# Local attention scores as four 64x64 array tiles, undoubled keys and a new two-row order, in an eight-core adaLN block

## The chip, the cores and the metric

The kernel runs on the eight cores of one Trainium2 chip. Each core works on its own two batch rows, and no core talks to another. The metric is device time in microseconds of the slowest core; the profile is one execution, taken on the slowest core. TensorE appears in it as PE (matmuls) and PEld (weight loads), VectorE as DVE, ScalarE as ACT, GpSimd as POOL, and the engine that issues DMAs as SP.

## The reference

Sixteen rows of 512 tokens by 128 channels pass through a modulated block. First a segmented attention with a recurrent memory (here "A half"), then a two-layer feed-forward transformer (here "F half"). All is float32.

```python
h = _layernorm(x) * (1 + ca) + sa
x = x + ga * _L0_attn_ref(h, Wq, Wk, Wv, Wout, betas)      # A half: 16 heads, 8 segments of 64
h = _layernorm(x) * (1 + cb) + sb
x = x + gb * _L0_ffn_ref(h, ...)                           # F half: 2 layers, 8 heads of 64
```

In each F layer the change touches the local attention: windows of 64 queries look at their own window and the one before it.

```python
q, k, v = split(shift_token(x) @ wqkv)      # 3 x 512 columns
q = rotary(l2norm(q) * qs);  k = rotary(l2norm(k) * ksc)
sim = einsum('bhwid,bhwjd->bhwij', bq, bk)  # bk: window w-1 and window w, 128 keys
attn = softmax(where(mask, -max, sim))      # 64 queries x 128 keys per head and window
out = einsum('bhwij,bhwjd->bhwid', attn, bv)
x = x + out @ wo                            # then layernorm, w1, gelu gate, w2
```

## The kernel before

Each core holds two rows, b = 0 and 1. The row is 4 tiles (t or i, 0 to 3) of 128 tokens, two windows each. The F half of a row runs 2 layers (l) of: project q, k, v for a tile (`f_project`, L689); multiply by the rotary tables on POOL (`f_rotate`, L1536, L1539, and for q the sum through the helper at L467); lengths and a reciprocal square root on DVE (`f_lengths` L1054 and L1060; `rsqrt` L872, L878, L882, L887, ten small instructions in a chain); scale (`f_scale`, L1088); transpose (`f_turn` on PE, L699); copy out of PSUM (`f_turn` on ACT, through the `copy` helper at L1266); scores (`f_scores`, L715); mask and maximum (`f_softmax`, L1101, L1105); exponential (`f_exp`, L1417); transpose (`f_open`, L726); times values (`f_read` on PE, L739) and division (`f_read` on DVE, L1115, L1118). After the four tiles come the tail of the layer: output projection (L757), layer norm, W1 (L778), gelu (L1437), W2 (L786).

Scores. Two heads (a pair, `hp`, 0 to 3) lie one above the other on the 128 partitions of FQT, the queries. The contraction is over 64 channels only, so the keys are kept in FKD with two copies per pair: in copy 0 the lower 64 partitions hold the even head and the upper are zero, in copy 1 the reverse. One matmul with a stationary 128x64 (queries of a pair, one window) and a moving 128x256 (both copies of 128 keys) then gives both heads. Its output goes to partitions 0 to 63 or 64 to 127 by the window's parity `wp`, so two matmuls lie in two column halves of the array. `f_scores` is called twice per tile, once for each half of the heads (k = 0: heads 0 to 3, k = 1: heads 4 to 7), each filling one PSUM bank with four matmuls. A float32 matmul shows as two MATMUL and two LDWEIGHTS records. The zero halves come from `f_clear` on POOL (L1524), once per row after the A half; FKD lies in memory that the A half uses. ACT fills the halves with two copies of 64 partitions each per tile (`f_turn` on ACT).

Banks. Each row owns four PSUM banks in the F half, handed out in a ring by `f_order`. A tile's tensor takes the bank used four tensors earlier, and waits until that was read. For tile i > 0 the scores S(i,0) take the bank of PT(i-1,1), and S(i,1) that of O(i-1,1), which DVE reads in the second `f_read` of tile i-1.

Order. Each engine runs in program order. A row's steps are a generator per engine, and strings (PE_TURNS, DVE_TURNS, ACT_TURNS, POOL_TURNS, SP_TURNS) written out by hand say which row takes its next step: `in_turns` walks them. In the strings of before, row 0 leads. Counted in steps of the DVE string, row 1 reaches the same point about 30 steps after row 0 through the A half (25 to 38), 17 to 41 later through layer 0, and 7 at the last tiles of layer 1.

Of the kernel before, what the change touches and what calls it, by code (L numbers as in the profile page):

```python
# [27 lines left out]
P = 128  # L28
CORES = 8
ROWS, T, D = 16, 512, 128  # L30
# [29 lines left out]
def half_rows(half):  # L60
    return slice(half * 64, half * 64 + 64)
# [85 lines left out]
def f_order():  # L147
# [22 lines left out]
    "01001101010010110101")  # L170
PE_TURNS = (
    "0100001111000000001100011000111000001000111000010110001011000110001110011111001111000101000111100011"
    "1000001100111001110111000111000110001110001100111000110001111000110000011100110011100011000110001111"
    "1011110011000111010000111000011010111101111111101001010001110011010010001100100011101010010100111001"
    "1100011100111001101010010110110100010101010111011110000000100010011111100100110101010100010100011111"
    "10001010010110011111110001001111001100110101010101001001011011010110100000010111111011")
DVE_TURNS = (
    "0100000000100000000001001010010010001111110111100111000011110111011000010000000100000111110100010000"
    "0111111111111111110111111001100000000000010000010000101111000000001011111111110111111100000011111011"
    "1010000100010010000000111100100010000111111111111110110000000000101011010111100000010101010111111111"  # L180
    "1111000000000111101011100001011010101010110000000000011001111101011101111101010101011010010010000000"
    "0001111011011111111111101001001010101010000000000000101010111111101011111010111110101100111100110000"
    "0010100000001010001111111111101011100000000110000100000111010101010101010000000111101010101100000001"
    "1111111111011001100010101010111010010010000000011111111111111110101111110000001010000000000101101110"
    "10101010101111111111101010101100110011001100000000000000110111111011111101101001110111")
ACT_TURNS = (
    "0100000000110000101000001111000000111100111110100011100001110000011011100010111101001111100111100010"
    "1010000000101100001011111000011111000010111110111100010000101101000011100010111110001111101111011110"
    "0001000000111001111001011000001100011111101100010000110011010111110110001100101111000010101111110000"
    "0000010110000011111010100010001101100111111110010000010100111111100111011000101110101010000111011100"  # L190
    "0111")
POOL_TURNS = (
    "01001001011000010011111100001001110110001001110110010010110011100101100111000000111101100101110011")


def adaln_block(nc, x, wq, wkv, wout, betas, wqkv, qsc, ksc, wo, lng, lnb, w1, b1, w2, b2, c, wmod,
                ident_d, sel_e_d, mask_d, rot_d, out):
    with ExitStack() as ctx:
# [83 lines left out]
        FKD = of_row("f", HP, 2, WIN + T)  # L282
# [201 lines left out]
        def _(pe):  # L484
# [219 lines left out]
            def f_scores(b, l, n):  # L704

                i, k = n // 2, n % 2
                yield

                pe.wait_ge(*s_fqT.of(b, l * NT + i + 1))
                pe.wait_ge(*s_fkT.of(b, l * NT + i + 1))  # L710
                pe.wait_ge(*f_free(b, "S", l, i, k))
                for hl in range(2):
                    for wp in range(2):
                        w, hp = 2 * i + wp, 2 * k + hl
                        last = mm(f_bank(b, "S", l, i, k)[half_rows(wp), hl * 256:(hl + 1) * 256],  # L715
                                  FQT[b][:, hp, w * WIN:(w + 1) * WIN], FKD[b][:, hp, :, w * WIN:w * WIN + 2 * WIN],
                                  start=True, stop=True)
                last.then_inc(f_ready[b], 1)
# [908 lines left out]
```

## Time and profile before

| | |
|---|---|
| time, median of 3 | 525.38 us (524.66 to 530.3) |
| profiled execution, span of the slowest core | 516.4 us |
| spans of the eight cores | 513.7 to 516.4 us |
| PE busy | 402.3 us (78%) |
| DVE busy | 396.5 us (77%) |
| ACT busy | 294.0 us (57%) |
| POOL busy | 188.8 us (37%) |
| score matmuls (L715) | 256 records, 35.9 us |
| key copies of 64 partitions by 512 (ACT) | 32, 18.8 us |
| memset of FKD (POOL) | 2, 7.9 us |

Busy time is the sum over the span and does not say what sets the end. The A half ends at about 215 us for row 0 and 238 us for row 1; the F half fills the rest. In the rows, the number after x is how many records were merged, and the bracket gives idle time of the engine just before and what ended it.

### The profile page before, as it was taken

How to read it: one execution, taken by the hardware profiler on the slowest of the kernel's cores; microseconds unless marked ns; L12 is line 12 of the kernel's file. 1: busy time of each engine (PE TensorE's matmuls, PEld its weight loads, DVE VectorE, ACT ScalarE, POOL GpSimd, SP SyncE). 2: the span in 40 equal slices, each digit the busy share in tenths (PEclk: the TensorE clock that was granted, in tenths of full speed). 3: DMA queues.
4: the chain of work that ended last, by engine and by line, in shares of the span. 5: the costliest groups of instructions: out<-in, count | busy, mean ns of one | idle time of the engine just before them, and what ended most of it. 6: DMA issues, size and time to landing. Idle time of an engine off the chain costs nothing.

```text
span 516.4 us, 10029 instructions; the slowest of 8 cores (513.7 to 516.4 us)
## 1 busy us (share of the span) xinstructions
PE 402.3 (78%) x3572; PEld 284.9 (55%) x3572; DVE 396.5 (77%) x1011; ACT 294.0 (57%) x665; POOL 188.8 (37%) x175
## 2 busy tenths in 40 slices
PE   2797989899889988746376877788878597678885
PEld 2686878688777776633134445553333444465432
DVE  5848687766377767987879999964877799996673
ACT  1296896766687767404257956752328585567221
POOL 8011231733141515448396563000339664420000
PEclk9998999999899999968597998998989798789999
DMA  7770000000000000000001100000010100000001
GB/s 199 219 208 2 1 1 2 2 3 1 1 2 2 1 2 1 2 2 21 21 21 43 32 2 12 1 2 0 12 31 22 43 21 12 12 1 1 2 0 41
DMA packets 9872, 12.94 MB, mean 25 GB/s; under 512 B 2912, under 2 KB 6624, under 8 KB 9696
## 3 DMA queue, kind: packets, MB, share of 16 engines
q1 hardware_dynamic: 9824, 12.30, 9.1%
q8 instruction: 29, 0.48, 0.4%
q14 instruction: 19, 0.16, 0.1%
HBM read 8.05 MB, written 0.52 MB: 17 GB/s over the span
## 4 chain that ended last, share of the span: by engine, by line
DVE 29%; PE 18%; issue 7%; ACT 4%; POOL 1%; DVEq 0%; POOLq 0%; ACTq 0%
DVE rs L872 3%; PE bank L757 3%; DVE rt L878 3%; PE bank L689 3%; PE bank L778 3%; DVE rowmem L1101 3%; DVE rs L887 2%; DVE var L1054 2%; DVE rt L882 2%; DVE rowmem L467 2%; ACT WKV L1417 2%; PE bank L786 2%; PE bank L715 1%; DVE fmax L1105 1%; ACT rowmem L1266 1%
## 5 line engine op out<-in xcount | busy, mean ns | idle before, releaser
L1266 ACT ACTIVATE rowmem<-bank 64x256 f32<-64x256 f32 (+2 forms) x334 | 158.5, 487 | 101.9 <-PE bank L650 29.5
L1536 POOL TENSOR_TENSOR rowmem<-rowmem,ROT 128x512 f32<-128x512 f32 x32 | 41.1, 1285 | 76.9 <-ACT rowmem L1266 76.9
L1514 POOL TENSOR_TENSOR rowmem<-rowmem 128x256 f32<-128x256 f32 x28 | 22.6, 823 | 97.5 <-DVE rowmem L1010 97.5
L1502 POOL TENSOR_TENSOR rowmem<-rowmem,KEEP 128x1040 f32<-128x1040 f32 x16 | 38.2, 2396 | 50.8 <-ACT rowmem L1266 35.6
L689 PE MATMUL bank<-WQKV,rowmem 128*128 128x512 f32 x96 | 51.2, 660 | 5.5 <-DVE rowmem L1046 5.5
L1417 ACT ACTIVATE WKV<-rowmem,fmax 128x128 f32<-128x128 f32 x128 | 40.7, 392 | 20.8 <-DVE fmax L1105 20.7
L599 PE MATMUL bank<-rowmem 128*64 128x130 f32 x480 | 35.1, 286 | 11.6 <-DVE rowmem L995 5.6
L715 PE MATMUL bank<-rowmem 128*64 128x256 f32 x256 | 35.9, 410 | 8.2 <-issue 4.6
L1539 POOL TENSOR_TENSOR rowmem<-rowmem,ROT 128x512 f32<-128x512 f32 x32 | 40.7, 1273 | 0.0
L467 POOL TENSOR_TENSOR WQ<-rowmem 128x256 f32<-128x256 f32 x32 | 23.6, 759 | 40.4 <-PE bank L699 40.1
L599 PEld LDWEIGHTS bank<-rowmem 128*64 128x64 f32 x480 | 26.7, 139 | 17.7 <-DVE rowmem L995 7.1
L995 DVE TENSOR_TENSOR rowmem<-bank,rowmem 64x256 f32<-64x256 f32 x56 | 23.6, 422 | 15.9 <-ACT rowmem L1266 15.3
L521 PE MATMUL bank<-rowmem,WKV 128*128 128x128 f32 x256 | 33.5, 285 | 0.3
L521 PEld LDWEIGHTS bank<-rowmem,WKV 128*128 128x128 f32 x256 | 30.9, 197 | 2.6 <-issue 1.4
L689 PEld LDWEIGHTS bank<-WQKV,rowmem 128*128 128x128 f32 x96 | 17.6, 204 | 25.0 <-issue 20.2
L715 PEld LDWEIGHTS bank<-rowmem 128*64 128x64 f32 x256 | 18.1, 143 | 22.4 <-issue 17.8
L726 PE MATMUL bank<-ID,WKV 128*128 128x128 f32 x128 | 22.8, 308 | 9.7 <-ACT WKV L1417 7.8
L1054 DVE TENSOR_REDUCE var<-rowmem 128x8 f32<-128x512 f32 x32 | 20.8, 677 | 9.8 <-ACT rowmem L1379 9.8
L1266 ACT ACTIVATE WKV<-bank 128x512 f32<-128x512 f32 x32 | 18.9, 593 | 16.6 <-PE bank L726 16.6
L739 PEld LDWEIGHTS bank<-rowmem,WKV 128*64 128x64 f32 x512 | 20.7, 154 | 13.3 <-ACT WKV L1266 9.1
L739 PE MATMUL bank<-rowmem,WKV 128*64 128x65 f32 x512 | 24.1, 243 | 4.6 <-ACT WKV L1266 4.6
L1101 DVE TENSOR_TENSOR rowmem<-MASK,bank 128x512 f32<-128x512 f32 x32 | 21.7, 679 | 6.6 <-PE bank L715 6.4
(127 smaller groups left out, 882.6 us busy)
## 6 DMA issues: line engine op xcount, KB each, us to landing
rowmem<-rowmem SPq DMA_DIRECT2D x28, 130.0 KB, 2.3
WQKV<-in_wqkv SPq DMA_DIRECT2D x1, 1536.0 KB, 8.9
WKV<-in_wkv SPq DMA_DIRECT2D x1, 1024.0 KB, 11.7
ROT<-in_rot_d SPq DMA_DIRECT2D x2, 512.0 KB, 10.3
W<-in_w SPq DMA_DIRECT2D x1, 682.0 KB, 6.8
X<-in_x SPq DMA_DIRECT2D x2, 256.0 KB, 5.1
WQ<-in_wq SPq DMA_DIRECT2D x1, 512.0 KB, 8.5
WOUT<-in_wout SPq DMA_DIRECT2D x1, 512.0 KB, 4.3
```

The costliest lines, as they stand in the source:

```text
L467: return tensor_tensor(normed[b][w][:, :, mine], qka[b][:, w, :, mine], qkb[b][:, w, :, other], ALU.add)
L521: last = mm(a_bank(b, "kv", g, k)[:, cl * cols:(cl + 1) * cols], WKV[:, KVC * k + cl, :], hT[b][:, g * NPG:(g + 1) * NPG, :, :].rearrange( ...
L599: last = mm(a_bank(b, name, n, k)[half_rows(p2), jl * VW:(jl + 1) * VW], weights[:, hh, :], values[:, hh, :], start=True, stop=True)
L689: mm(f_bank(b, *name)[:, :], hsT[b][:, t * P:(t + 1) * P], WQKV[:, l, w * INNER:(w + 1) * INNER], start=True, stop=True).then_inc(f_ready[ ...
L715: last = mm(f_bank(b, "S", l, i, k)[half_rows(wp), hl * 256:(hl + 1) * 256], FQT[b][:, hp, w * WIN:(w + 1) * WIN], FKD[b][:, hp, :, w * WI ...
L739: last = mm(f_bank(b, "O", l, i, k)[half_rows(wp), hp * (DH + 1):(hp + 1) * (DH + 1)], PTf[b][:, hp, wp * 64:wp * 64 + 64], v[:, i, 4 * k ...
L1101: v.tensor_tensor(Sm[s % 2][b], mask, f_bank(b, "S", l, i, k)[:, :].rearrange("p (a t) -> p a t", a=4), ALU.subtract)\
L1266: return f(o, i, ACT.Copy)
L1417: last = f(Pf[b][:, h, :], Sm[s % 2][b][:, h, :], ACT.Exp, scale=-1.0, bias=fmax[b][:, s % 2, h:h + 1])
L1502: g_.tensor_tensor(VG[b][:, :, :], VD[b][:, m * HH:(m + 1) * HH, :], KEEP[:, :, :], ALU.mult).then_inc(s_vg[b], 1)
L1536: g_.tensor_tensor(qka[b][:, w, :, :], qk[b][:, w, :, :], ROT[:, l, 2 * w, t, :].unsqueeze(1).broadcast_to([P, LH, DH]), ALU.mult)\
L1539: g_.tensor_tensor(qkb[b][:, w, :, :], qk[b][:, w, :, :], ROT[:, l, 2 * w + 1, t, :].unsqueeze(1).broadcast_to([P, LH, DH]), ALU.mult)\
```

## The change

1. `f_scores` is one step per tile. Stationary operands are 64x64 (one head's queries of one window: 64 channels by 64 queries), moving ones 64x128. The four combinations of head parity (`par`, which rows of the array) and window parity (`wp`, which columns) are four tiles of the array. Each parity writes a bank of its own: bank 0 now holds heads 0, 2, 4, 6 and bank 1 heads 1, 3, 5, 7. Both banks must be free before the first matmul.
2. The keys are FK, a single copy without zero halves; ACT fills a tile of them with one 128x512 copy.
3. POOL clears only the 64 columns ahead of the first window (4 x 64 per partition, in place of 4608).
4. The value head (`2 * hp + k`) and the place of the output heads (`k:LH:2`) follow the new split of heads.
5. All five turn strings are new. PE_TURNS has 470 steps in place of 486; the others are as long as before. In the new DVE string the two rows run side by side: the gap between the rows at a like point is at most 13 steps in the A half and at most 5 from the first scores on. The string changes row 520 times in 786 steps (309 before).

```diff
-        FKD = of_row("f", HP, 2, WIN + T)
+        FK = of_row("f", HP, WIN + T)
@@ f_scores
-                pe.wait_ge(*f_free(b, "S", l, i, k))
-                for hl in range(2):
-                    for wp in range(2):
-                        w, hp = 2 * i + wp, 2 * k + hl
-                        last = mm(f_bank(b, "S", l, i, k)[half_rows(wp), hl * 256:(hl + 1) * 256],
-                                  FQT[b][:, hp, w * WIN:(w + 1) * WIN], FKD[b][:, hp, :, w * WIN:w * WIN + 2 * WIN],
-                                  start=True, stop=True)
-                last.then_inc(f_ready[b], 1)
+                for par in range(2):
+                    pe.wait_ge(*f_free(b, "S", l, i, par))
+                for hp in range(HP):
+                    for par in range(2):
+                        for wp in range(2):
+                            w = 2 * i + wp
+                            last = mm(f_bank(b, "S", l, i, par)[half_rows(wp), hp * 2 * WIN:(hp + 1) * 2 * WIN],
+                                      FQT[b][half_rows(par), hp, w * WIN:(w + 1) * WIN],
+                                      FK[b][half_rows(par), hp, w * WIN:w * WIN + 2 * WIN],
+                                      start=True, stop=True)
+                        if hp == HP - 1:
+                            last.then_inc(f_ready[b], 1)
@@ f_read on PE and on DVE
-                                  PTf[b][:, hp, wp * 64:wp * 64 + 64], v[:, i, 4 * k + hp, :], start=True, stop=True)
+                                  PTf[b][:, hp, wp * 64:wp * 64 + 64], v[:, i, 2 * hp + k, :], start=True, stop=True)
-                v.tensor_tensor(on[b][:, 4 * k:4 * k + 4, :], o[:, :, 0:DH],
+                v.tensor_tensor(on[b][:, k:LH:2, :], o[:, :, 0:DH],
@@ the row's order on PE
-                        yield from f_scores(b, l, 2 * i)
-                        yield from f_scores(b, l, 2 * i + 1)
+                        yield from f_scores(b, l, i)
@@ f_turn on ACT
-                for par in range(2):
-                    last = copy(FKD[b][half_rows(par), :, par, WIN + t * P:WIN + (t + 1) * P],
-                                f_bank(b, "qkT", l, t, 1)[half_rows(par), :].rearrange("p (a t) -> p a t", a=HP))
-                last.then_inc(s_fkT[b], 1)
+                copy(FK[b][:, :, WIN + t * P:WIN + (t + 1) * P],
+                     f_bank(b, "qkT", l, t, 1)[:, :].rearrange("p (a t) -> p a t", a=HP)).then_inc(s_fkT[b], 1)
@@ f_clear on POOL
-                g_.memset(FKD[b][:, :, :, :], 0.0).then_inc(s_zero[b], 1)
+                g_.memset(FK[b][:, :, 0:WIN], 0.0).then_inc(s_zero[b], 1)
```

The strings themselves are left out here; what the prediction says of them is counted from them.

## Rows read from the trace of the kernel before

**Rows 1.** The page: span; busy time; PE's busy tenths in 40 slices of 12.9 us.
```profile
span 516.4 us, 10029 instructions; the slowest of 8 cores (513.7 to 516.4 us)
...
PE 402.3 (78%) x3572; PEld 284.9 (55%) x3572; DVE 396.5 (77%) x1011; ACT 294.0 (57%) x665; POOL 188.8 (37%) x175
...
PE   2797989899889988746376877788878597678885
```

**Rows 2.** Stretches: start:end, length, busy of each engine, PE clock, DMA share, GB/s.
```profile
213.00:262.00 49.00, 27.55 (x161) 16.45 (x158) 38.47 (x99) 15.45 (x30) 28.22 (x27) 0.76 0.05 11
262.00:340.00 78.00, 59.08 (x508) 37.21 (x507) 74.56 (x175) 52.31 (x122) 37.09 (x35) 0.93 0.08 19
340.00:400.00 60.00, 49.45 (x178) 22.86 (x174) 41.66 (x110) 26.25 (x49) 21.27 (x20) 0.94 0.06 14
400.00:460.00 60.00, 42.97 (x336) 28.81 (x334) 55.84 (x128) 37.46 (x87) 30.84 (x29) 0.85 0.08 19
480.00:516.40 36.40, 27.21 (x94) 12.06 (x92) 22.07 (x72) 6.00 (x8) 0.00 (x0) 0.97 0.05 15
```

**Rows 3.** Timeline, 213 to 262 us: start, duration, engine, line, operation.
```profile
218.99 4.40 DVE L872 TENSOR_SCALAR rs<-var 128x4 int32<-128x4 int32 x1
219.43 3.93 POOL L1524 MEMSET rowmem<- 128x4608 f32 x1
226.27 2.00 PE L599 MATMUL bank<-rowmem 128*64 128x130 f32 x16 [5.13 <-DVE rowmem L995]
...
239.27 3.93 POOL L1524 MEMSET rowmem<- 128x4608 f32 x1
240.23 7.88 DVE L872 TENSOR_SCALAR rs<-var 128x4 int32<-128x4 int32 x1
...
251.09 1.11 PE L675 MATMUL bank<-ID,rowmem 128*128 128x128 f32 x4 [10.69 <-DVE rowmem L907]
```

**Rows 4.** Groups by form, POOL: count, busy, mean ns, idle before.
```profile
L467 POOL TENSOR_TENSOR WQ<-rowmem 128x256 f32<-128x256 f32 x32 | 23.6, 759 | 40.4 <-PE bank L699 40.1
...
L1521 POOL MEMSET rowmem<- 64x512 f32 x2 | 1.0, 517 | 0.0
```

**Rows 5.** Timeline: one step each of L551, L715 and L739 on PE.
```profile
59.83 0.65 PE L551 MATMUL bank<-rowmem,SELE 128*32 128x128 f32 x16
262.79 1.08 PE L715 MATMUL bank<-rowmem 128*64 128x256 f32 x8
302.62 0.69 PE L739 MATMUL bank<-rowmem,WKV 128*64 128x65 f32 x16
```

**Rows 6.** The chain that ended last, pieces with scores: start, duration.
```profile
337.62 1.08 PE bank L715 x8
339.29 1.01 PE bank L715 x8
...
473.81 1.04 PE bank L715 x8
```

**Rows 7.** Waits, 250 to 516 us: in total, times, longest.
```profile
DVE rowmem L1101 <- PE bank L715: 6.4, 6, 2.0
PE bank L715 <- DVE rowmem L1118: 3.3, 2, 2.3
```

**Rows 8.** Groups by form: ACT's key copies, two DVE groups.
```profile
L1266 ACT ACTIVATE rowmem<-bank 64x512 f32<-64x512 f32 x32 | 18.8, 588 | 1.8 <-PE bank L699 1.6
L878 DVE TENSOR_TENSOR rt<-rs 128x16 f32<-128x16 f32 x48 | 21.9, 457 | 0.8
L1118 DVE TENSOR_TENSOR rowmem<-bank,recO 128x256 f32<-128x256 f32 x32 | 13.4, 421 | 0.5
```

**Rows 9.** Timeline, 302 to 312 us: DVE's small steps beside POOL.
```profile
309.03 1.28 POOL L1539 TENSOR_TENSOR rowmem<-rowmem,ROT 128x512 f32<-128x512 f32 x1
309.15 1.20 DVE L878 TENSOR_TENSOR rt<-rs 128x16 f32<-128x16 f32 x1
310.80 0.17 DVE L878 TENSOR_TENSOR rt<-rs 128x16 f32<-128x16 f32 x1
```

More of the change, by code:

```diff
@@ L169 @@
 SP_TURNS = (
-    "01001101010010110101")
+    "10100101100110101010")
 PE_TURNS = (
[L172 to L175, printed above, removed]
@@ L186 @@
-ACT_TURNS = (
[L187 to L191, printed above, removed]
+    "0110011010001110101000011100011100110010100111010001110000110111001001110011000110110010100110100001"
@@ new lines @@
+    "0110110011110000011111000011011101101011001111000011100101011011001010011101100011010000110100010011"
+    "0001101100101001101001101110011110011011000001001101010110110001000111001110011010110001011100001110"
+    "1110010101001110100100010101001001101011010100010101111100101010101110000101101001101101010100010110"
+    "1000101010110010110110010011010011010011001101010101000101011011101010")
+DVE_TURNS = (
+    "0100110010011100001100010010011101111010100101000010111111010101000011101000101001010010010000101111"
+    "1111110010001000101011111110110101100100111101011010101001101101011010000001011110101101000000010101"
+    "0001011010001010010101011010110110111110010101110111000100000100000000010110101010110111111010110110"
+    "1010101010110001110010100100110100010011110101010101001101110010101011001000101100111011001001010101"
+    "0101001111010101010100110101001111010010001010101010100001101101010100010110101100110011001100110011"
+    "0101010101101010101010101000110110101100011011010101010101100001010101010111011011000101010101010110"
+    "1010010101010100100100110110001011011010101010110110010010010100011001110100101100111010101010101101"
+    "00001010101010010111001100110011010100110011001010101010110101010101000111011010110010")
@@ L192 @@
+ACT_TURNS = (
+    "1010001110100001100010101110000111110100011001011110010010110100011101000001111101001101010010110011"
+    "1010000111110010111101001101100000011011100011111000010000110100001110100001111100010011111110000101"
+    "0100101000110000101111110101110001010110101001010111010101101100001100110110100001010100100111010011"
+    "1010010010010011101011101011010111001100010010011001001101010011001100111001010101001101000110110100"
+    "1011")
 POOL_TURNS = (
-    "01001001011000010011111100001001110110001001110110010010110011100101100111000000111101100101110011")
+    "10101000110100011010011101111000110010110010100101010101101010110100110100101001110100110001001011")
@@ L702, in f_turn, with f_scores @@
                     last.then_inc(f_ready[b], 1)
[L704 to L706 removed]
+            def f_scores(b, l, i):
                 yield
```

9 lines of the change are left out of this document (removed).

## The prediction

> **What bounds the kernel now.** I read the page first. Neither PE nor DVE is busy all the time: 402 and 397 us of 516 [rows 1]. That alone says only that the limit changes along the way, so the page's slices come next. PE shows 7 to 9 tenths in every slice from the second to the sixteenth (13 to 206 us), which is the A half; then it falls to 7, 4, 6, 3. The change does not touch any instruction of the A half, only the order of its steps.
>
> The stretches of the F half come third [rows 2]. In 262 to 340 us DVE is busy 74.6 of 78 us, in 400 to 460 us 55.8 of 60: the attention stages belong to DVE, and time saved on PE or ACT there comes through only where DVE waits for it. The places where DVE is not full are the seam between the halves (38.5 of 49 us, with PE at 27.6), the tail of layer 0 (41.7 of 60) and the tail of layer 1 (22.1 of 36.4).
>
> Fourth is the timeline of the seam, since a busy DVE need not be a working one. One DVE instruction on 128x4 elements takes 4.40 us and another 7.88 us [rows 3]. The same line with its small neighbours takes 0.17 us when it is alone [rows 9]. Beside each stands POOL's memset of FKD, 3.93 us. The first DVE instruction ends as the memset ends (218.99 + 4.40 = 223.39; 219.43 + 3.93 = 223.36). The second began 1 us into the other memset and stayed until POOL's four rotations behind it were through, at 248.11. PE then has gaps of 5.13 and 10.69 us, both ended by DVE. So the memset is work on the path, though it runs on the least busy engine.
>
> The waits come last. DVE waits for scores 6 times, 6.4 us in all [rows 7]. The chain passes through seven score pieces, 7.3 us; four of them are two pairs, both banks of one tile behind each other [rows 6].
>
> **The memset.** 4608 columns become 256. The nearest row is 512 columns on 64 partitions, 0.52 us [rows 4]; half of its columns give 0.26 by proportion. I take 0.35. Each row of the batch saves 3.93 - 0.35 = 3.6 us, the two 7.2 us. Behind the first memset nothing else on POOL holds DVE; the rotations behind the second were ready (they ran back to back), so they move up by the same 3.6. Bounds: 0 if DVE is somewhere else when the memset runs in the new order, 7.4 if the memset is at 0.26. I take 7.2, since the norm's small steps follow the same event (the last A result) that releases the memset, in either order.
>
> **The scores on PE.** Before, a bank costs 8 records of 256 columns, 1.08 us, twice per tile [rows 5]. After, a tile has 32 records of 128 columns. No row shows 64-row tiles. What they cost is bounded by three rows. L551 uses four column tiles of 32 with 128 columns each: 16 records in 0.65 us, and L739 gets 16 records with 64-wide loads through in 0.69. If four tiles of 64x64 run together as L551's do, 32 records are eight rounds. L715's four rounds of 256 columns took 1.08, so 1.08 - 0.65 = 0.43 us is four rounds of 128, 0.22 us is the tail, and eight rounds with it are 1.08 us for both banks. If only the two column halves overlap, it is about 2, as now. If nothing overlaps, 3.6 to 4.3 us. I take 1.08, as L551 is the nearest: four tiles, same columns. That takes 16 x 1.08 = 17 us off PE, but of the path only the second member of each pair: two pairs on the chain, 2 x 1.0 = 2.0 us. A lone bank was there after 1.08 us and now is after about 1.0, since both banks finish together: nothing. With two overlapping only, a lone bank comes 1 us later, three on the chain, +3 in place of -2; with none, 3 x 2.5 + 2 x 1.5 = +10 us.
>
> Between a full-row step and the new one the array changes its form. The step of L739 at 302.62 us (two column tiles) stands behind one form and ahead of another and shows 0.69 us, hardly more than its stream [rows 5]. The Trainium skill (TensorEngine Tiling (Array Packing), Key Properties) says that changing the tiling mode drains TensorE. By that rule each of the 16 score steps would pay for two drains; with the tail of 0.22 us each this is an estimated 7 us of PE and about 1 us of the path, and the sum would end 1 us higher.
>
> **The key copy on ACT.** Two copies of 588 ns become one of the same length [rows 8]: ACT sheds 9.4 us. While DVE is full this hides behind it. It shows where transposes, copies and scores follow each other with DVE waiting; I count two such places (the first scores at the seam and the last tiles), 2 x 0.6 = 1.2 us. Bounds 0 and 3.
>
> **The new wait.** Scores of tile i now need O(i-1,1)'s bank before either half, so PE cannot start them until DVE's second `f_read` of tile i-1 is done. Behind the waiting matmul, PE holds the projection of tile i+2 and the other row's steps. Before, the first bank could be filled earlier, and DVE had 1 to 13 steps of the other row between that read and its next `f_softmax`. In the new string it has 1 to 4; at each of the six tile boundaries the leading row has only the other row's last read, 0.42 + 0.17 = 0.6 us [rows 8, 9], against 1.08 us of scores. DVE then stands for 0.5 us: 6 x 0.5 = 3.0 us. Two such stalls exist already, 3.3 us, the longest 2.3 [rows 7], so up to 6 x 2.3 = 14 is possible, and 0 if the copies of the keys end later anyway.
>
> **The order.** Before, row 1 is some 30 DVE steps behind; one row's small steps alternate with the other's large ones. Afterwards both rows are at the same stage. I find reasons on both sides (rivals 1 and 2) and take 0 beyond the 3.0 above.
>
> **The sum.** 516.4 - 7.2 - 2.0 - 1.2 + 3.0 = 509.0 us for the span. The median of the runs lies 525.4 - 516.4 = 9.0 us above the span of the profiled execution, so 518.0 us. Division by 525.38 gives 1.4% less time.
>
> **Rival 1: the side-by-side order closes the seam.** PE's gaps there are 15.8 us and I counted 7.2 of them. If two rows entering the F half together let the second row's transposes and projections fill the rest, 8.6 us more are saved: 509.4 us. For it: PE is busy 27.6 of 49 us there [rows 2]. Against it: both rows then want the same engine at the same time.
>
> **Rival 2, the other sign: small DVE steps of both rows behind POOL.** DVE's two-input steps stall while POOL rotates: L878 takes 1.20 us beside L1539 and 0.17 alone [rows 9]. Its 48 instances average 457 ns [rows 8], that is 0.29 x 48 = 14 us lost already. In the new string the twenty small steps of both rows stand one behind the other, and POOL has both rows' rotations, 2 x (4 x 1.28 + 2 x 0.76) = 13.3 us [rows 4, 9], in one burst. If L878 averages 0.80 us, it costs 0.34 x 48 = 16.5 us more: 534.5 us. It decides from about 12.7 us, an average of 0.72. For it: DVE is the bound of that stage, so each stall counts. Against it: the rotations of a tile need ACT's copies of it, and may fall under the softmax, which in that place showed no such stall.
>
> **Rival 3: the gains are hidden anyway.** If the first-row memset in the new order runs while DVE reads PSUM, and pairs of scores are behind a full DVE, 5 of the 10.4 us remain, and the wait takes 3: about 523 to 526 us. For it: DVE at 96% in 262 to 340 us.
>
> **Rival 4: the four tiles do not overlap.** +10 in place of -2: 530 us at worst, 523 with half overlap. Against it: four column tiles do overlap [rows 5].
>
> **How the numbers follow.** My forecast (513 to 523 us) 0.40; rival 1 0.22; rival 2 0.18; rival 3 0.14; rival 4 0.06. A run of this kernel tells about 1% from no change, so the borders are 520.1 and 530.6. Faster: 0.25 of the forecast's 0.40, rival 1 whole, 0.04 of rival 3: 0.51. Slower: rival 2, 0.18. Within 1%: the rest, 0.31. The range: below 505 lies 0.04 (more than the seam), above 531 some 0.14 of rival 2. So 505 to 531.
>
> **What the next profile would show.** L1524 at about 0.35 us and no L872 above 2.5 us. The new score matmul (line 716 or near) with 512 records, 32 in 1.1 us; if it takes 2.1 or 4, the tiles overlap by half or not at all. 16 copies of 128x512 in place of 32 of 64x512. DVE waits for scores about twelve times, briefly; waits of 2 us would break the term of 3.0. L878's mean near 457 ns; above 720 rival 2 holds. The first scores ahead of 250 us in place of 260.7 us for both rows would speak for rival 1. The forecast is wrong above all if DVE's busy time in the attention stages moves by over 10 us either way without any of its instructions having changed.

## The result, and the profile after

| | before | changed |
|---|---|---|
| time, median (runs) | 526.89 us (524.66 to 530.3; 5) | 533.48 us (533.36 to 534.73; 5) |
| ratio, 95% interval | | 1.0153 [1.0105, 1.0201] |
| span of the profiled execution | 516.4 us | 531.6 us |
| PE / DVE / ACT / POOL busy | [rows 1] | 429.7 / 337.5 / 282.1 / 179.3 us |

I had forecast 518.0 us, 1.4% less. The kernel became 1.5% slower, and 533.5 us lies outside the range of 505 to 531.

The page of the changed kernel, its span, its busy times, PE's granted clock in 40 slices and the chain of waits by engine:

```profile
span 531.6 us, 10525 instructions; the slowest of 8 cores (521.8 to 531.6 us)
PE 429.7 (81%) x3828; PEld 318.8 (60%) x3828; DVE 337.5 (63%) x1011; ACT 282.1 (53%) x649; POOL 179.3 (34%) x175
PEclk9988888888888898996766787785787697788677
PE 55%; DVE 18%; ACT 15%; issue 10%; DMA 1%; POOL 0%; SPq 0%; ACTq 0%; DVEq 0%; POOLq 0%
```

PE's busy time went up by 27 us, although the change shortens its score steps; DVE's went down by 59 although the diff changes only where one group of its instructions writes; and the chain runs through PE for 55% of the span. (In the page of before it ran through DVE for 29% and through PE for 18%, but there it was followed back only to 208 us, so the two are not like for like.) The clock line holds the explanation of the first. The slices from the third to the fourteenth lie in the A half, whose instructions nobody changed, and all of them read 8. In the page of before the same slices read 9, but for two:

```profile
PEclk9998999999899999968597998998989798789999
```

By stretches of the span, the changed kernel on its slowest core (columns: stretch, its length, busy time and records of PE, weight load, DVE, ACT and POOL, the granted clock, the DMA share and GB/s):

```profile
20.00:25.00 5.00, 5.00 (x82) 5.00 (x80) 3.89 (x3) 1.73 (x4) 0.00 (x0) 1.00 1.01 344
25.00:30.00 5.00, 5.00 (x56) 4.81 (x52) 0.00 (x0) 4.40 (x10) 0.00 (x0) 0.86 0.77 209
30.00:35.00 5.00, 5.00 (x39) 5.00 (x39) 4.21 (x9) 3.67 (x9) 0.00 (x0) 0.81 0.82 208
...
60.00:187.00 127.00, 118.27 (x1308) 105.52 (x1305) 78.10 (x200) 80.38 (x191) 40.01 (x36) 0.81 0.01 2
180.00:185.00 5.00, 5.00 (x53) 4.79 (x50) 1.56 (x7) 2.42 (x6) 2.23 (x4) 0.81 0.01 3
185.00:190.00 5.00, 5.00 (x41) 5.00 (x41) 0.65 (x2) 1.87 (x6) 0.00 (x0) 0.86 0.00 0
190.00:195.00 5.00, 5.00 (x46) 5.00 (x46) 3.80 (x10) 4.62 (x13) 0.00 (x0) 1.00 0.00 0
262.00:340.00 78.00, 61.70 (x610) 43.14 (x608) 58.46 (x185) 49.12 (x113) 44.44 (x43) 0.73 0.11 25
400.00:460.00 60.00, 45.20 (x441) 31.26 (x439) 45.49 (x137) 39.04 (x87) 39.45 (x38) 0.78 0.14 32
```

and the long stretch of the A half in the kernel before:

```profile
60.00:187.00 127.00, 113.89 (x1402) 97.64 (x1395) 88.58 (x216) 89.61 (x214) 43.83 (x36) 0.99 0.01 2
```

At about 26 us the clock falls from 1.00 to 0.81 of full speed, stays there for some 160 us, and is back at 1.00 at about 189 us. This is neither of the two levels of 1.2 and 2.4 GHz (0.50 and 1.00), but a steady value in between. All eight cores of this execution have it. Compared with before, PE is busy 4.4 us more in those 127 us and leaves 94 fewer matmul records. That is one half of the story; the runs below show on which chips it happens, what changes how often it happens and what it costs. What starts it stays open.

The rows that the prediction had asked for, of the changed kernel. A step of scores on PE (timeline), the memset of the seam, a small DVE step and the mask step that waits for the scores (lines, forms apart: count, busy us and mean ns, idle before), and the same wait in the list of waits (total, times, longest):

```profile
320.46 1.29 PE L716 MATMUL bank<-rowmem 64*64 64x128 f32 x32 [0.21 <-issue]
```

```profile
L1524 POOL MEMSET rowmem<- 128x256 f32 x2 | 0.6, 304 | 0.0
```

```profile
L880 DVE TENSOR_TENSOR rt<-rs 128x16 f32<-128x16 f32 x48 | 7.4, 170 | 0.0
L1103 DVE TENSOR_TENSOR rowmem<-MASK,bank 128x512 f32<-128x512 f32 x32 | 21.6, 682 | 22.5 <-PE bank L716 22.5
```

```profile
DVE rowmem L1103 <- PE bank L716: 22.5, 11, 4.7
```

The scores stand in 1.29 us here, at a clock of 0.81. The memset takes 0.30. L880 (L878 before) averages 170 ns against 457 [rows 8]. The waits for scores come 11 times instead of 6, and cost 22.5 us instead of 6.4 [rows 7].

On the offset between a time and a span: wherever both are on record, a time is 1.7 to 1.9 us above the slowest core's span (533.4 for 531.6). So before's profiled execution of 516.4 us is one of about 518.2 us. The 9.0 us that I added were no fixed overhead. The spans and clocks of before's recorded runs are not on record, but in the experiments many of its executions have a lowered clock on some of their cores, and the profiled one has not; that its recorded runs were of this kind is an inference. One more word on reading the tables: a median is taken over all runs, a ratio from those alone in which neither die was disturbed against the other, so that a ratio is not the quotient of two medians.

### The profile page after: what moved, and what is told of

The parts are those of the page before. It is cut to its first block, busy times and chain, and to the rows that moved or that the text cites. A ratio compares the mean times of both kernels' runs of the same rounds, so it can differ in the third digit from the quotient of the medians.

```text
span 531.6 us, 10525 instructions; the slowest of 8 cores (521.8 to 531.6 us)
## 1 busy us (share of the span) xinstructions
PE 429.7 (81%) x3828; PEld 318.8 (60%) x3828; DVE 337.5 (63%) x1011; ACT 282.1 (53%) x649; POOL 179.3 (34%) x175
## 4 chain that ended last, share of the span: by engine, by line
PE 55%; DVE 18%; ACT 15%; issue 10%; DMA 1%; POOL 0%; SPq 0%; ACTq 0%; DVEq 0%; POOLq 0%
PE bank L521 6%; PE bank L781 5%; PE bank L689 5%; ACT rowmem L1268 5%; PE bank L699 4%; PE bank L599 4%; PE bank L659 4%; PE bank L716 3%; ACT WKV L1417 3%; PE bank L507 3%; PE bank L760 3%; PE bank L742 3%; PE bank L729 3%; PE bank L789 2%; PE bank L639 2%
## 5 line engine op out<-in xcount | busy, mean ns | idle before, releaser
L1268 ACT ACTIVATE rowmem<-bank 64x256 f32<-64x256 f32 (+1 forms) x318 | 147.3, 483 | 114.1 <-PE bank L650 33.6
L689 PE MATMUL bank<-WQKV,rowmem 128*128 128x512 f32 x96 | 53.8, 716 | 0.8 <-DVE rowmem L1048 0.8
L599 PE MATMUL bank<-rowmem 128*64 128x130 f32 x480 | 37.1, 303 | 6.5 <-DVE rowmem L1012 3.1
L476 DVE COPY rowmem<-bank 128x512 f32<-128x512 f32 x16 | 11.1, 691 | 43.8 <-PE bank L659 33.7
L689 PEld LDWEIGHTS bank<-WQKV,rowmem 128*128 128x128 f32 x96 | 21.0, 228 | 28.3 <-issue 26.6
L599 PEld LDWEIGHTS bank<-rowmem 128*64 128x64 f32 x480 | 30.1, 150 | 11.4 <-DVE rowmem L1012 4.7
L1103 DVE TENSOR_TENSOR rowmem<-MASK,bank 128x512 f32<-128x512 f32 x32 | 21.6, 682 | 22.5 <-PE bank L716 22.5
L521 PE MATMUL bank<-rowmem,WKV 128*128 128x128 f32 x256 | 35.5, 305 | 0.0
L521 PEld LDWEIGHTS bank<-rowmem,WKV 128*128 128x128 f32 x256 | 34.3, 219 | 0.4 <-issue 0.2
L729 PE MATMUL bank<-ID,WKV 128*128 128x128 f32 x128 | 25.7, 341 | 10.4 <-ACT WKV L1417 10.0
L742 PE MATMUL bank<-rowmem,WKV 128*64 128x65 f32 x512 | 24.6, 255 | 9.9 <-ACT WKV L1268 9.8
L781 PE MATMUL bank<-rowmem,W 128*128 128x512 f32 (+1 forms) x48 | 29.5, 779 | 1.8 <-DVE rowmem L1138 1.8
L729 PEld LDWEIGHTS bank<-ID,WKV 128*128 128x128 f32 x128 | 17.8, 169 | 18.0 <-ACT WKV L1417 14.3
L536 PE MATMUL bank<-ID,rowmem 128*128 128x128 f32 x128 | 21.3, 304 | 7.9 <-DVE rowmem L941 7.0
```

The costliest lines, as they stand in the source:

```text
L521: last = mm(a_bank(b, "kv", g, k)[:, cl * cols:(cl + 1) * cols], WKV[:, KVC * k + cl, :], hT[b][:, g * NPG:(g + 1) * NPG, :, :].rearrange( ...
L599: last = mm(a_bank(b, name, n, k)[half_rows(p2), jl * VW:(jl + 1) * VW], weights[:, hh, :], values[:, hh, :], start=True, stop=True)
L689: mm(f_bank(b, *name)[:, :], hsT[b][:, t * P:(t + 1) * P], WQKV[:, l, w * INNER:(w + 1) * INNER], start=True, stop=True).then_inc(f_ready[ ...
L729: last = nc.tensor.transpose(f_bank(b, "PT", l, i, k)[:, h * P:(h + 1) * P], Pf[b][:, h, :], ID[:, :])
L742: last = mm(f_bank(b, "O", l, i, k)[half_rows(wp), hp * (DH + 1):(hp + 1) * (DH + 1)], PTf[b][:, hp, wp * 64:wp * 64 + 64], v[:, i, 2 * hp ...
L781: mm(f_bank(b, name, l, k)[0:n, :], W1[:, l, off + o:off + o + n], lnT[b][:, :], start=True, stop=True)\
```

## The experiments

Fourteen runs on four chips, called W, X, Y and Z here. The recorded times were taken apart from them, on a chip that behaves like Z. Ratios are always against the kernel before on the same chip. The first runs ask which part of the change does what.

### 1. The changed instructions in the old order (W)

```diff
-    "0110011010001110101000011100011100110010100111010001110000110111001001110011000110110010100110100001"
+    "0100001111000000001100011000111000001000111000010110001011000110001110011111001111000101000111100011"
```

and so on for the strings of all five engines (of PE's two old score turns per tile the first is kept).

> The changed kernel in every instruction, but with the row order of before (all five strings; of PE's two score turns per tile the first is kept). Theory C (the new order brings the granted PE clock down to 0.81 in the A half, and that costs the time): clock 1.00 in 60 to 180 us, and the costed savings show: 512 to 520 us. Theory L (side-by-side rows in the F half make new waits, the clock matters little): the same 512 to 520. Theory T (the four-tile scores, the shared banks or the single keys are what costs): no better than 527, up to 535.

Measured: 516.71 us (514.79 to 520.42), ratio 0.9887 [0.9842, 0.9931]. By this ratio the instructions alone make the kernel faster by 1.1%. About half of that is the base: on W, 10 of before's 13 executions have a pair of cores with a mean clock under 0.895. The cores at 0.895 or more span 512.85 us here (median of 70) and 515.9 in before (74), which is 0.6%. Its seam (timeline):

```profile
219.36 0.77 DVE L874 TENSOR_SCALAR rs<-var 128x4 int32<-128x4 int32 x1
219.80 0.30 POOL L1524 MEMSET rowmem<- 128x256 f32 x1
223.01 0.66 PE L599 MATMUL bank<-rowmem 128*64 128x130 f32 x8 [1.50 <-DVE rowmem L997]
225.45 1.12 PE L675 MATMUL bank<-ID,rowmem 128*128 128x128 f32 x4 [0.91 <-DVE rowmem L909]
```

The 4.40 us instruction of [rows 3] is a 0.77 us one, and PE's gap of 5.13 us ahead of L599 is 1.50. The gap of 10.69 us ahead of the second row's transposes is still 7.76, and they begin at 245.25 us in place of 251.09. The first scores follow at 254.8 us, 5.9 earlier than before, yet the span of 515.1 us is only 1.3 shorter: most of what the seam gives is lost behind it. Waits for scores are 8.0 us in 5 times, against 6.4 before [rows 7], and PE's waits for DVE's read of the shared bank 5.1 us against 3.3. The shared bank thus adds under 2 us of either wait in the old order.

### 2. The old instructions in the new order (W)

The reverse: the kernel before with the new strings, where each score turn of PE becomes two.

> The kernel of before in every instruction, but in the new row order (each score turn of PE doubled). Theories C and L: slower than the changed kernel by what the edit saves, 538 to 548 us; C adds that the clock is 0.81 from about 28 to 187 us. Theory T: close to the kernel of before, 522 to 530 us.

Measured: 528.98 us, ratio 1.0148 [1.0066, 1.0231]. The A half is at a clock of 0.99, so what is seen is the order itself. The wait for scores, in the list of waits:

```profile
DVE rowmem L1101 <- PE bank L715: 30.1, 16, 5.3
```

With the old tiles it is longer than with the new ones. So it is the side-by-side order that makes DVE stand for the scores, and not the pair's common start; the quick tiles pay part of it back. The time lies in the range of theory T, though experiment 1 has spoken against T; theories C and L had both put it at 538 us or more.

### 3. A half in the old order, F half in the new (W)

The same kind of edit: for each engine the steps of the A half stand in before's order, and behind them those of the F half in the new one.

> The changed kernel; each engine takes the A half's steps in the order of before and the F half's in the new order (row 0's F half waits for row 1's A half). Theory C: clock back at 1.00 in the A half, 518 to 526 us. Theory L: the F half keeps its waits, 530 to 536 us.

Measured: 512.39 us, ratio 0.9826 [0.9703, 0.995]; on this chip 0.8% under experiment 1, and below both ranges expected. The intervals of the two ratios overlap, the executions hardly do (509.8 to 514.9 us against 514.8 to 520.4). So the new order is worth something in the F half once the tiles are quick.

### 4. The changed kernel with zero data in the A half (W)

```diff
-                                    MOD[:, b, 1:2], MOD[:, b, 0:1], ALU.mult, ALU.add).then_inc(s_hT[b], 1)
+                                    0.0, 0.0, ALU.mult, ALU.add).then_inc(s_hT[b], 1)
```

> The changed kernel, but the A half's input after the norm is multiplied by zero, so queries, keys and values of the A half are zero; the same instructions in the same order. If the clock falls with the current that the operands draw, it stays at 1.00 in the A half and the time is 512 to 524 us; that is what the order is worth at full clock. If it falls with how busy PE is, whatever it multiplies, it is 0.81 again and the time 531 to 536 us.

Measured: 513.11 us, ratio 0.9866 [0.9716, 1.0017]. By itself this says little, since the unaltered changed kernel has no run on this chip to stand beside it.

### 5. The changed kernel, unaltered, twice more (X, Y)

> The changed kernel unaltered, beside the kernel of before on one chip. The old-structure kernel in the new order kept its clock at 0.99 in 60 to 187 us, so it is open whether the 0.81 of the changed kernel's profile belongs to the order. Theory C (the order of the A half, with these tiles, brings the clock down): 0.81 again, 531 to 535 us. Theory D (that fall came from outside the kernel, in those runs): clock 0.95 to 1.00 in the A half and 513 to 522 us.

> The changed kernel unaltered, on whatever chip this call gets. If the chip is one that lowers the clock for it, 0.81 in the A half and 531 to 536 us, as in the first measurement (533.5); if not, clock near 1.00 and 510 to 516 us (511.7 in the second).

Measured: 511.73 us (511.42 to 513.66), ratio 0.9868 [0.9848, 0.9889] on X; 514.74 us, ratio 0.9879 [0.9799, 0.9959] on Y. The very kernel that was 1.5% slower is 1.3% faster here. The page and two stretches of the run on X:

```profile
span 510.6 us, 10525 instructions; the slowest of 8 cores (507.5 to 510.6 us)
PE 389.6 (76%) x3828; PEld 290.3 (57%) x3828; DVE 339.5 (66%) x1011; ACT 281.6 (55%) x649; POOL 179.6 (35%) x175
PEclk9998999899999998996776898897898699888879
```

```profile
60.00:187.00 127.00, 111.06 (x1365) 97.78 (x1364) 83.21 (x211) 86.19 (x206) 40.07 (x37) 0.99 0.01 2
262.00:340.00 78.00, 58.61 (x692) 43.72 (x692) 59.67 (x182) 53.46 (x128) 37.98 (x36) 0.85 0.08 17
```

The clock of the A half is 0.99, and in 262 to 340 us 0.85 against 0.73. The first transposes of the F half (L675) begin at 240.9 us here and at 249.0 in the recorded profile: of the 21.0 us between the spans of 510.6 and 531.6, 8.1 arise ahead of the seam and 12.9 behind it.

### 6. A half new, F half old (X)

The counterpart of experiment 3.

> The changed kernel; the A half in the new order, then the F half in the order of before (lag of some 20 to 40 DVE steps). Theory C: clock 0.81 in the A half and 530 us or more. Theory D: clock near 1.00; then it says what each half's order is worth: beside A old, F new (512.4 us) and both old (516.7 us) it should give 518 to 524 us if the new A order costs and the new F order gains about 4 us.

Measured: 531.94 us, ratio 1.0271 [1.0227, 1.0316], with 0.96 as the clock of the slowest core's A half. The time is that of theory C and the clock that of theory D, so neither foresaw it: the mix is the worst of all without any fall of the clock. As I read it, and no run tests this, the A half's new order leaves both rows side by side at the seam while the F half's old order wants them apart. What is shown is that the two halves of an order can't be valued independently.

### 7. Zero data, and the A-old kernel, beside the unaltered one (Y)

> The changed kernel with the A half's input multiplied by zero (queries, keys and values of the A half are zero), beside the unaltered one on the same chip. Where that has 0.81: current theory 1.00 and 510 to 518 us, busy-share theory 0.81 and 531 to 536 us. Where that has 1.00, both theories say the same as it, within 1%.

> The changed kernel with the A half's steps in the order of before, the F half's in the new one, on the same chip. Where the unaltered one has 0.81 in the A half: if the order of the A half brings the clock down, 1.00 here and 510 to 518 us; if the chip has a lower clock for everything, 0.81 here too and over 525. Where the unaltered one has 1.00: within 1% of it, the two A orders being worth the same.

Measured: 514.7 us, ratio 0.988 [0.9805, 0.9956] with zero data; 510.35 us, ratio 0.9805 [0.973, 0.9881] with the A half in the old order. In the A half the clock of the two profiles of the changed order stays at 0.96 to 1.00 on Y, and there zero data changed nothing (514.7 against 514.74): the data had no effect on the time where it had none on the clock. Without a fall in the A half its new order costs 0.7% by the ratios. Their intervals overlap, but the cores with a mean clock of 0.895 or more say nearly the same: 509.1 us (28 cores) against 506.25 (32), 0.6%.

### 8. The wide memset given back (Y, and later Z)

```diff
+                g_.memset(rowmem[:, b, 0:4608], 0.0).then_inc(s_wide[b], 1)
+                pool.wait_ge(*s_wide.of(b, 1))
```

at the head of `f_clear`, once in experiment 1's kernel and once in the changed one.

> The changed kernel in the order of before (516.7 us, 0.989 of the kernel of before, in its first run), with POOL clearing 4608 columns per row again at the head of the clearing step. If the term of the memset in the prediction is right (7.2 us), the ratio to the kernel of before goes from 0.989 to 1.002, about 7 us more. If the memset was hidden, it stays at 0.989.

> The changed kernel in its own order, with POOL clearing 4608 columns per row again. In the order of before this cost 9 us (ratio 0.989 to 1.006). If it lies on the path in the new order as well, 7 to 10 us over the unaltered kernel; if both rows' clears stand behind each other and DVE waits once for both, the same 7 to 8; if DVE is not at a one-input step then, 0 to 3.

Measured: 523.26 us, ratio 1.0062 [1.0019, 1.0106] in the old order; against experiment 1's 0.9887, measured on W, that is 1.8%, or 9 us, but on W the base has lowered cores in most executions (experiment 1). In the new order 538.83 us, ratio 1.0103 [1.0061, 1.0145], 4.3 us above the changed kernel's 534.54 on the same chip. Where it stands then (timeline):

```profile
244.63 3.94 POOL L1522 MEMSET rowmem<- 128x4608 f32 x1 [7.23 <-DVE X L1028]
249.65 3.94 POOL L1522 MEMSET rowmem<- 128x4608 f32 x1
```

Both rows' memsets come one behind the other, each with its 3.94 us. The 4.3 us lie between the ranges expected.

To take the bases out, the next table compares single cores: all those whose mean clock over the span is 0.895 or more, over all executions (median span in us, number of cores in brackets).

| kernel, chip | its cores | before's cores, same chip |
|---|---|---|
| new tiles, old order, W | 512.85 (70) | 515.9 (74) |
| the same with the wide memset, Y | 517.95 (74) | 514.55 (98) |
| old tiles, new order, W | 525.95 (32) | 515.9 (74) |
| changed, X | 509.0 (40) | 514.85 (66) |
| changed, Y | 509.1 (28) | 514.55 (98) |
| A half old, F half new, W | 506.8 (28) | 515.9 (74) |
| A half old, F half new, Y | 506.25 (32) | 514.55 (98) |
| A half new, F half old, X | 528.35 (28) | 514.85 (66) |

By these cores the memset in the old order is worth 5.1 us (517.95 - 512.85), or 6.5 if each is first set against before on its own chip; not 9. And with the wide memset in place the new tiles, the single keys and the shared bank gain nothing in the old order: 3.4 us more than before on the same chip, in agreement with the ratio of 1.0062, whose interval lies above 1. The edit is not quite before's clearing, as its memset stands ahead of the small ones and the narrow one of 0.30 us stays, but that does not turn a gain into this loss. Which part costs it was not tested.

### 9. Four kernels on a chip whose clock does fall (Z)

Three of them stand here, the fourth is the one above.

> The changed kernel unaltered, on the chip this call gets. Three chips so far gave it a clock of 0.96 to 1.00 in 60 to 187 us and 511.7 to 514.7 us; the first measurement 0.81 and 533.5. Clock near 1.00: 510 to 516 us. A chip that lowers it: 531 to 536 us.

> The changed kernel with the A half in the order of before. At a clock near 1.00 it was 510.4 and 512.4 us, 0.980 and 0.983 of the kernel of before; the same again if the A half's old order is worth about 0.5% over the new. Where the unaltered changed kernel has 0.81: 1.00 and 510 to 518 us if its A order is the cause, 0.81 and over 525 us if not.

> The changed kernel with queries, keys and values of the A half at zero. Where the unaltered one has 0.81: 1.00 and 510 to 518 us if the operands' current is the cause, 0.81 and 531 to 536 us if it is not. At a clock near 1.00: equal to the unaltered one within 0.5%.

Measured, with the kernel before at 534.16 us there (525.75 to 537.37, 19 runs):

| kernel | median us | ratio | pairs of cores with a lowered clock |
|---|---|---|---|
| changed | 534.54 | 1.0103 [1.0066, 1.014] | 39 of 44 |
| A half old, F half new | 527.04 | 0.9841 [0.9722, 0.996] | 8 of 20 |
| changed, zero data in A | 524.56 | 0.9825 [0.9741, 0.9909] | 0 of 16 |
| before | 534.16 | 1 | 14 of 76 |

The last column counts, over all executions, pairs of cores (0 and 1, 2 and 3, and so on) whose mean clock over the span is under 0.83. Lowered cores of before span 533.8 us (median), its cores above 0.92 span 515.8; a time is that of the slowest core, so before has a long time there as soon as one pair falls. The bound of 0.83 takes in the long falls only: 61 of before's 76 pairs, and all 80 of the other three kernels, are under 0.895. No profile of before shows a fall, so where in the span its falls lie is not known. Of the times expected, the changed kernel's came (531 to 536 us). The 527.0 us of the kernel with A half old, with 0.81 on its slowest core, is the outcome named for an order that is not the cause; only the count over the pairs shows that it changes how often the clock falls. The zero data kept the clock as the current's case says, but its 524.6 us lie between the two ranges, since the F half had a fall of its own.

The same stretch, 60 to 187 us, in the three kernels' profiles, changed first (a lowered core, then a core at full clock of the same execution):

```profile
core 0: us, PE busy (x) PEld busy (x) DVE busy (x) ACT busy (x) POOL busy (x), PEclk, DMA share, GB/s
60.00:187.00 127.00, 118.23 (x1310) 105.48 (x1307) 78.39 (x200) 80.72 (x192) 40.06 (x36) 0.81 0.01 2
...
60.00:187.00 127.00, 110.88 (x1360) 97.52 (x1354) 83.18 (x211) 85.98 (x206) 40.04 (x36) 0.99 0.01 2
```

A half old, F half new, again a lowered core and one at full clock:

```profile
60.00:187.00 127.00, 123.22 (x1333) 107.56 (x1331) 84.66 (x207) 86.53 (x207) 42.44 (x35) 0.81 0.01 2
...
60.00:187.00 127.00, 113.87 (x1417) 97.59 (x1408) 88.72 (x217) 89.71 (x215) 43.89 (x36) 1.00 0.01 2
```

The changed kernel with zero data in A, cores 0 and 3, and core 3 in 262 to 340 us:

```profile
60.00:187.00 127.00, 111.20 (x1366) 97.75 (x1364) 83.27 (x211) 85.93 (x207) 40.05 (x36) 0.99 0.01 2
...
60.00:187.00 127.00, 112.58 (x1366) 98.84 (x1366) 83.33 (x211) 86.08 (x207) 40.02 (x36) 0.97 0.01 2
262.00:340.00 78.00, 64.06 (x674) 47.31 (x675) 58.91 (x178) 52.66 (x127) 37.97 (x36) 0.72 0.07 16
```

Three things follow. First, with zero data the same instructions, just as dense, keep 0.97 to 1.00: what lowers the clock in the A half goes with the operands' values, and PE's busy share alone is not it. The Trainium skill (TensorE: Matmul & The Clock Gate, Part 1) describes such a limiter, which answers to the current that dense matmuls draw, lowers the clock to 13/16 and leaves all-zero operands alone. The 0.81 and the zero data's 0.97 to 1.00 agree with it. Its account has a whole die fall together once three of its cores run dense matmuls; the measurement differs, since in this chip's A-old profile cores 2 and 3 keep 1.00 beside six at 0.81, and in the changed kernel's cores 6 and 7 keep 0.99; and on W, X and Y eight dense cores keep 0.96 to 1.00.

Second, the order of the A half changes how often: 39 of 44 pairs in 11 executions against 8 of 20 in 5, with the same instructions and the same F half. Third, the F half has its own loss. With zero data the seam is reached at 240.4 us (L675), as early as on X, and yet the span ends at 522.8 and not at 510.6: 12.2 us arise behind the seam, where the clock is 0.72 against 0.85. On this chip the changed kernel thus pays about 10 us for the A half's fall (534.5 - 524.6) and 13 in the F half (524.6 - 511.7 of X); the second is an estimate across two chips.

What in the new A order brings the fall about is not settled. It isn't a denser middle: at full clock PE is busy 110.9 us of the 127 with 1360 records, against 113.9 with 1417 in the old order. The difference that I saw first is in the start. PE's timeline from 20 us on, before:

```profile
19.62 4.56 PE L507 MATMUL bank<-rowmem,WQ 128*64 128x128 f32 x52
24.11 3.84 PE L521 MATMUL bank<-rowmem,WKV 128*128 128x128 f32 x32
27.88 1.97 PE L507 MATMUL bank<-rowmem,WQ 128*64 128x128 f32 x32
```

and after:

```profile
19.69 6.89 PE L507 MATMUL bank<-rowmem,WQ 128*64 128x128 f32 x106
26.51 7.75 PE L521 MATMUL bank<-rowmem,WKV 128*128 128x128 f32 x56
```

Before, the full-width matmuls (L521) come 32 at a time between narrower ones; after, 56 in a row, and in the recorded profile the clock falls as they begin. The other traces speak against this long run as the trigger. In the A-old profile on Z the clock of core 6 falls inside a run of 32:

```profile
22.42 4.14 PE L521 MATMUL bank<-rowmem,WKV 128*128 128x128 f32 x32
24.00:25.00 1.00, 1.00 (x11) 1.00 (x10) 1.00 (x1) 0.92 (x3) 0.00 (x0) 0.92 1.00 338
25.00:26.00 1.00, 1.00 (x10) 1.00 (x10) 0.93 (x3) 0.47 (x1) 0.00 (x0) 0.81 1.10 307
```

In the changed kernel's profile on Z that of core 4 falls about a microsecond ahead of its first L521:

```profile
25.00:26.00 1.00, 1.00 (x18) 0.87 (x14) 0.00 (x0) 1.00 (x3) 0.00 (x0) 0.81 0.95 307
26.07 8.15 PE L521 MATMUL bank<-rowmem,WKV 128*128 128x128 f32 x59
```

And on X the same long run passes at a clock of 1.00:

```profile
28.04 7.67 PE L521 MATMUL bank<-rowmem,WKV 128*128 128x128 f32 x64
```

Four profiles show the fall in the A half: the recorded one and those on Z of the changed kernel, of it with the wide memset, and of A half old. In all their 28 fallen cores it begins between 24.6 and 28.8 us and ends between 186.5 and 189.0 us, 160 to 163 us later, whichever order the A half has and whatever PE does at that moment. So the order of the A half changes how often the clock falls, not when. PE is fully busy in that stretch in either order, and the DMA engines are mostly at 0.8 or more while the weights load. Whether that takes part was not tested, nor was a kernel in which only the start's order is undone.

## Why the prediction was wrong

**The sum and its terms.** At full clock the whole comes out: forecast was a span of 509.0 us; measured on X is 510.6, and 511.7 for the time, or 1.3% less where I had said 1.4%. The terms do not, so this closeness is luck.

- **The memset** (-7.2) is work on the path, as read: it now takes 0.30 us (0.35 taken). Its size was wrong: giving it back costs 5 to 6.5 us in the old order (experiment 8) and 4.3 in the new one, in place of 7.2.
- **The scores on PE** (1.08 us for both banks) are confirmed by the first timeline below: 32 records in 1.10 us, so four tiles run at once, as L551 let expect. The second is the same step just after a pause of PE (6.86 us, ended 2.8 us ahead of it): 1.99 us, in a stretch with a granted clock of 0.50, the 1.2 GHz level. The cost of a score step hangs more on what PE did before it than on the tiles. The gain of 2.0 us on the path does not show (see the key copy). With the 0.22 us of tail inside the 1.10, no drain at the change of form shows; PE stands idle ahead of score steps for 4.1 us in 7 times on X, against 4.6 in 5 before. So the 1 us that I had worked out by the rule of the Trainium skill (TensorEngine Tiling (Array Packing), Key Properties) isn't seen here.

```profile
312.18 1.10 PE L716 MATMUL bank<-rowmem 64*64 64x128 f32 x32 [0.30 <-issue]
...
267.36 1.99 PE L716 MATMUL bank<-rowmem 64*64 64x128 f32 x32 [0.86 <-issue]
```

- **The key copy on ACT** (-1.2) was not measured by itself. ACT is busy 281.6 us on X, 12.4 less than before. Together with the quick scores it was to save 3.2 us; in the old order, with the wide memset in place, tiles, keys and the shared bank together cost 3.4 us (experiment 8).
- **The new wait** (+3.0, bounds 0 to 14) was mis-sized. The waits for scores on X:

```profile
DVE rowmem L1103 <- PE bank L716: 20.5, 11, 4.7
```

20.5 us against 6.4 before is +14, at the upper bound; this is idle time of DVE, and how much of it is on the path isn't shown. The count of about twelve was right (11), the size of 0.5 us each was not: they last up to 4.7. Nor was the cause. Experiments 1 and 2 tie the wait to the order: 8.0 us with the new tiles in the old order, 30.1 with the old tiles in the new one. It isn't the pair that must wait for the second read, as I had argued: PE's list of waits on X has none for it (5.1 us in experiment 1). Three of the 11 waits, 11.7 us, are the first scores of both rows in layer 0 (3.08 and 3.93, PE at a clock of 0.50) and the first of layer 1 (4.67). That the second row wants its projection and scores at the same time as the first is how I explain it; it is argued from the order.

- **The order** (0 beyond the wait) is the step that failed, twice. At full clock, with the new tiles, it costs 2.9 us in the A half (509.1 against 506.25 on Y) and gains 6 in the F half (512.85 to 506.8 on W), about 3 us less in all, while with the old tiles it costs 10 (525.95 against 515.9 on W). It moves DVE's work in the F half: 339.5 us busy on X against 390.7 in experiment 1, which has the same instructions. Of these 51 us, 36 are in L880, L884 and L889 on 128x16 (59.2 us together in experiment 1, 23.4 on X), which no longer stand beside POOL's rotations: 1 of the 144 overlaps one on X, 45 in experiment 1. The one form that was watched, on X:

```profile
L880 DVE TENSOR_TENSOR rt<-rs 128x16 f32<-128x16 f32 x48 | 8.6, 194 | 0.0
```

In experiment 1, with the old order, it still is 449 ns. So the order gives DVE back tens of us and takes part of them again in waits for PE (chain: PE 43%, DVE 25% on X); that the mis-sized terms nearly cancel is luck of this sum. And on the chip where the clock falls often, the order of the A half makes it fall in nearly every execution. I had said that the change touches no instruction of the A half, only the order of its steps, and priced that at nothing; it was what decided the recorded result. That zero operands prevent it and that the old order makes it rarer is shown (experiment 9); how the order does this stays open.

**The base.** "The median of the runs lies 9.0 us above the span" was taken for a constant. It is 1.7 to 1.9 us wherever it is on record; the other 7.2 were, most likely, already the sign that this kernel's clock falls in some executions and not in the profiled one. The recorded loss can be split by groups, which add up by construction: at full clock 518.2 - 511.7 = 6.5 us are gained. The recorded runs of before lie 526.9 - 518.2 = 8.7 us above their full-clock time, those of the changed kernel 533.5 - 511.7 = 21.8 above theirs. 6.5 - 21.8 + 8.7 = -6.6 us, which is the recorded loss.

**The rivals.** Rival 1 (the seam closes) didn't happen: the first scores on X are at 267.4 us, later than the 260.7 of before, and PE waits for DVE at the seam three times, for 3.72, 1.93 and 6.86 us:

```profile
240.87 1.11 PE L675 MATMUL bank<-ID,rowmem 128*128 128x128 f32 x4 [3.72 <-DVE rowmem L909]
...
244.98 12.69 PE L689 MATMUL bank<-WQKV,rowmem 128*128 128x512 f32 x24
...
264.53 1.12 PE L699 MATMUL bank<-ID,WQ 128*128 128x128 f32 x4 [6.86 <-DVE WQ L1090]
```

Rival 2 (small DVE steps behind POOL) forecast 534.5 us, close to the recorded time, and is refuted all the same: its sign is that L878 rises above 720 ns, and it fell to 170 to 194. Rival 3 (gains hidden) is wrong in its time, by the full-clock ratio of 0.987, but not in its mechanism: of the 10.4 us the memset gives 4.3, and the scores and the keys show no gain in the old order. Rival 4 (no overlap) falls with the 1.10 us. What decided the recorded result was none of them. Nowhere did I ask whether the new order could change what PE's clock does, though the page prints that clock beside PE's busy share.

**The best version.** A half in the old order, F half in the new, with the new tiles: 0.9826 [0.9703, 0.995], 0.9805 [0.973, 0.9881] and 0.9841 [0.9722, 0.996] on three chips. It is faster than before on each, the falling chip included, and under the changed kernel wherever both ran. Against the changed kernel's 0.9868 (X) and 0.9879 (Y) the intervals overlap; the gain over it is secure on Z (527.0 against 534.5 us).

## What to carry to other kernels

An edit of the order is an edit of the load on PE: before calling unchanged instructions free, compare the granted clock of their stretch, over all cores and over more than one execution. Subtract the slowest core's span from each timed run; if the difference isn't the same for the runs and for the profiled execution, the profile shows another condition than the median does. And test an order apart from the instructions it came with: here the instructions gave 1.1% (0.6% by cores of equal clock), the new order by itself took 1.5%, the two together gave 1.2 to 1.3% where the clock did not fall, and with the old order kept in the A half 1.6 to 2.0%. And when two ratios from different chips are set against each other, look at the clocks of both bases first: here 9 us shrank to 5 to 6.5.

## What the runs showed of the hardware that I had not expected

- The granted clock has a steady value of 0.81 beside 1.00 and 0.50. It held for 160 to 163 us, in the recorded profile on all eight cores, on Z in some profiles on some pairs of cores and not on others, and in the profiles of W, X and Y not at all in the A half. Those chips are not free of it: single executions on each have pairs with a mean clock under 0.83. In whole times the chip Z costs the changed kernel 534.5 - 511.7 = 22.8 us against X, 4.5%, half of it or more in the F half, where from 262 to 340 us its cores read 0.72 to 0.78 in place of 0.84 to 0.87.
- Zero operands in the A half keep the clock there at 0.97 to 1.00 with the same PE load, 0 of 16 pairs against 39 of 44.
- Four 64x64 tiles of f32 run at once in full: 32 records of 128 columns in 1.10 us. A record of 128 columns lasts 269 ns at its median, against 379 for one of 256 before.
